# A Perceiver block on one core: cross-attention with a running maximum, query rows on partitions

## The diff under test

Queries now lie on the partitions of the scores, and a step takes one block of 128 queries and one chunk of 512 context rows; there are 16 steps (`NS`), in turns of both blocks. The scores stay in a PSUM bank. VectorE reduces them to a row maximum and keeps a running one; ScalarE takes the exponential from PSUM with the shift as its bias, and the factor (`fade`) by which older sums shrink. TensorE transposes p, ScalarE and VectorE make its high and low parts from PSUM, TensorE weighs, and VectorE adds each step's product into `acc` with the fade. The stored scores and the maximum over all of them are gone, and so are the warming matmuls in self-attention. More expert weights are loaded early (`W1_EARLY` 7 for 5, `W2_EARLY` 4); the rest follows after the last weighing. The tokens are permuted on loading, so that a block of 128 holds the tokens of four experts; the self-attention of both blocks now runs in turns behind the loop, and the experts of group 0 start when block 0 is done.

The diff, cut to its core:

```diff
-    RAW_RING, T_RING, P_RING = 3, 2, 3
-    W1_EARLY = 5
+    RAW_RING, T_RING, C_RING, P_RING = 3, 2, 3, 2
+    W1_EARLY, W2_EARLY = 7, 4
...
+            sp.wait_ge(pv_done, NS)
...
+            load_w1(7)
+            for e in range(W2_EARLY, E):
+                load_w2(e)
...
# TensorE
+            def scores(n):
+                k, t = divmod(n, TT)
+                own_rows = slice(t * P, (t + 1) * P)
+                if n >= 2:
+                    pe.wait_ge(p_ready, n - 1)
+                for c in range(DC):
+                    pe.wait_ge(gH_ready, c + 1)
+                    pe.wait_ge(tH_ready, DC * k + c + 1)
+                    mm(S_bank[n % 2], gH[:, c, own_rows], tH[:, k % T_RING, c], start=(c == 0), stop=False)
+                    pe.wait_ge(gL_ready, c + 1)
+                    mm(S_bank[n % 2], gL[:, c, own_rows], tH[:, k % T_RING, c], start=False, stop=False)
+                    pe.wait_ge(tL_ready, DC * k + c + 1)
+                    last = mm(S_bank[n % 2], gH[:, c, own_rows], tL[:, k % T_RING, c], start=False,
+                              stop=(c == DC - 1))
+                last.then_inc(s_done, 1)
+
+            def turn_p(n):
+                pe.wait_ge(p_ready, n + 1)
+                if n >= 1:
+                    pe.wait_ge(pL_ready, n)
+                for b in range(JB):
+                    last = transpose(turned_p_bank(n)[:, b * P:(b + 1) * P], p_sb[:, n % P_RING, b * P:(b + 1) * P])
+                last.then_inc(pT_done, 1)
+
+            def weigh(n):
+                k, t = divmod(n, TT)
+                if n >= TT:
+                    pe.wait_ge(acc_ready, n - TT + 1)
...
+                for b in range(JB):
+                    mm(A_bank[t][:, 0:D + 2], pH[:, n % P_RING, b * P:(b + 1) * P], cH[:, k % C_RING, b],
+                       start=(b == 0), stop=False)
...
+            scores(0)
+            bias_scores()
+            scores(1)
+            turn_p(0)
+            for n in range(NS):
+                if n + 2 < NS:
+                    scores(n + 2)
+                if n // 2 + 2 < NC:
+                    turn_ctx(n // 2 + 2, n % 2)
...
+                if n + 1 < NS:
+                    turn_p(n + 1)
+                weigh(n)
...
# ScalarE
+            def exps(n):
+                k, t = divmod(n, TT)
+                act.wait_ge(shift_ready, n + 1)
...
+                A(p_sb[:, n % P_RING], S_bank[n % 2], ACT.Exp, bias=shift[:, t, k % 2:k % 2 + 1],
+                  scale=XSCALE).then_inc(p_ready, 1)
+                if k:
+                    A(fade[:, t, k % 2:k % 2 + 1], shift[:, t, (k - 1) % 2:(k - 1) % 2 + 1], ACT.Exp,
+                      bias=shift[:, t, k % 2:k % 2 + 1], scale=-1.0).then_inc(fade_ready, 1)
...
# VectorE
+            def top(n):
+                k, t = divmod(n, TT)
+                dve.wait_ge(s_done, n + 1)
...
+                chain(V.tensor_reduce(highest, S_bank[n % 2], AX.X, ALU.max))
+                chain(V.tensor_scalar(lowest, highest, -XSCALE, own_bias, ALU.mult, ALU.subtract))
+                if k == 0:
+                    V.tensor_scalar(own_shift, lowest, own_bias, None, ALU.add).then_inc(shift_ready, 1)
+                else:
+                    V.scalar_tensor_tensor(own_shift, lowest, own_bias, shift[:, t, (k - 1) % 2:(k - 1) % 2 + 1],
+                                           ALU.add, ALU.min).then_inc(shift_ready, 1)
+
+            def low_p(n):
+                dve.wait_ge(pH_ready, n + 1)
+                V.tensor_tensor(pL[:, n % P_RING], turned_p_bank(n), pH[:, n % P_RING].bitcast(F32),
+                                ALU.subtract).then_inc(pL_ready, 1)
+
+            def gather(n):
...
+                    V.scalar_tensor_tensor(acc[:, t], acc[:, t], fade[:, t, k % 2:k % 2 + 1], A_bank[t][:, 0:D + 2],
+                                           ALU.mult, ALU.add).then_inc(acc_ready, 1)
...
+            for n in range(NS):
+                if n:
+                    gather(n - 1)
+                if n + 2 < NS:
+                    top(n + 2)
+                if n // 2 + 2 < NC:
+                    low_ctx(n // 2 + 2, n % 2)
+                if n + 1 < NS:
+                    low_p(n + 1)
...
```

More of the change, by code:

```diff
@@ L91, in perceiver_block @@
         root = sbuf("root", [P, TT, 5])
-        row_max = sbuf("row_max", [P, TT])
+        qbk_sb = sbuf("qbk_sb", [P, TT])
+        chunk_max = sbuf("chunk_max", [P, 2])
+        neg_max = sbuf("neg_max", [P, 2])
+        shift = sbuf("shift", [P, TT, 2])
+        fade = sbuf("fade", [P, TT, 2])
         inv_sum = sbuf("inv_sum", [P, TT])
@@ new lines, in perceiver_block @@
+        x_nat = rows
+        with ExitStack() as early:
+            raw = sbuf("raw_ctx", [P, RAW_RING, JB, D], F32, early)
+            cH = sbuf("cH", [P, C_RING, JB, D + 2], F32R, early)
+            cL = sbuf("cL", [P, C_RING, JB, D], F32R, early)
+            tH = sbuf("tH", [P, T_RING, DC, CHUNK], F32R, early)
+            tL = sbuf("tL", [P, T_RING, DC, CHUNK], F32R, early)
+            with ExitStack() as first_us:
+                pre = sbuf("prelude", [P, 6, 512], F32, first_us)
+            p_sb = sbuf("p_sb", [P, P_RING, CHUNK], F32, early)
@@ L126, in perceiver_block @@
[L126 to L136, removed]
         def prelude(n):
[L139 removed]
+            return pre[:, n].rearrange("p (a b) -> p a b", a=2)
@@ L176, in perceiver_block @@
[L176 to L182, removed]
+        T_bank, S_bank, A_bank = bank[0:2], bank[2:4], bank[4:6]
@@ new lines, in perceiver_block, with turned_p_bank, own @@
+        prep_bank = bank[7]
+        def turned_p_bank(n):
+            return bank[6] if n < NS - 1 else bank[1]
+        def own(t, n):
+            return bank[4 * t + n]
+        an_bank, xo_bank, x1_bank = ([own(t, n) for t in range(TT)] for n in (0, 1, 0))
+        q_bank, k_bank, v_bank = ([own(t, n) for t in range(TT)] for n in (1, 2, 3))
+        qT_bank, kT_bank = ([own(t, n) for t in range(TT)] for n in (1, 2))
+        a_home = [(1, 2), (0, 3)]
+        at_bank = [[own(t, 1), own(t, 2)] for t in range(TT)]
@@ new lines, in perceiver_block @@
+        y_bank, yn_bank, proj_bank = ([own(t, n) for t in range(TT)] for n in (0, 3, 1))
+        x2_bank, xa_bank, xaT_bank = ([own(t, n) for t in range(TT)] for n in (2, 0, 3))
+        f1_bank = [own(g, n) for g in range(EGN) for n in (1, 2)]
+        hT_bank = [own(g, n) for g in range(EGN) for n in (0, 3)]
+        f2_bank, yT_bank, fin_bank = ([own(g, n) for g in range(EGN)] for n in (1, 2, 0))
+        ld_x, ld_xp, ld_wk, ld_wq, ld_bq, ld_bk, ld_bv, ld_small, ld_rest, ld_nextb, ld_late, stored = (
+            sem(n) for n in ("ld_x", "ld_xp", "ld_wk", "ld_wq", "ld_bq", "ld_bk", "ld_bv", "ld_small", "ld_rest",
+                             "ld_nextb", "ld_late", "stored"))
@@ L267, in _ @@
             sp.dma_start(nextb_sb[:], row(next_b)).then_inc(ld_nextb, 16)
[L268 to L276, removed]
+            tiled = x[0].rearrange("(m t r) d -> m r t d", m=MICRO, t=TT)
+            for m in range(MICRO):
+                sp.dma_start(x_sb[m * MR:(m + 1) * MR], tiled[m]).then_inc(ld_xp, 16)
+            load_w1(0)
+            load_ctx(3)
+            load_w1(1)
+            load_w1(2)
+            load_ctx(4)
+            load_w1(3)
+            load_w2(0)
+            load_ctx(5)
+            load_w2(1)
+            load_w2(2)
+            load_ctx(6)
+            load_w2(3)
+            load_w1(4)
+            load_ctx(7)
+            load_w1(5)
+            load_w1(6)
+            sp.wait_ge(pv_done, NS)
             for g in range(EGN):
@@ L282, in _ @@
                                  ).then_inc(ld_late, 16)
[L283 to L290, removed]
+            load_w1(7)
+            for e in range(W2_EARLY, E):
+                load_w2(e)
             for t in range(TT):
                 sp.wait_ge(out_ready, t + 1)
-                sp.dma_start(out[0, t * P:(t + 1) * P, :], xres[:, t, :]).then_inc(stored, 16)
-            sp.wait_ge(stored, 16 * TT)
+                for m in range(MICRO):
+                    at = m * P + t * MR
+                    sp.dma_start(out[0, at:at + MR, :], xres[m * MR:(m + 1) * MR, t, :]).then_inc(stored, 16)
+            sp.wait_ge(stored, 16 * TT * MICRO)
         @block.gpsimd
@@ L340, in _ @@
                                     pattern=[[QUAD, STRIPS]], channel_multiplier=-1).then_inc(consts, 1)
+            low_rows(2)
             pool.wait_ge(ld_bv, 16)
+            pool.wait_ge(ld_xp, 16 * MICRO)
             for t in range(TT):
                 nc.gpsimd.tensor_tensor(xres[:, t], x_sb[:, t], bias_row[:], ALU.add).then_inc(xbv_ready, 1)
[L344 to L348, removed]
             nc.gpsimd.memset(v2[:], 0.0).then_inc(ones_ready, 1)
@@ L353, in _ @@
                 pool.wait_ge(ones_ready, 2 + par)
[L355 to L366, removed]
+            for k in range(3, NC):
+                low_rows(k)
             power(0, 0)
-            low_p(12)
+            power(1, 0)
```

(264 more changed lines are left out.)

504 lines of the change are left out of this document (150 added, 354 removed).

## What the kernel has to compute

```python
def xattn(q_in, k_v):                      # q_in = layernorm(x), k_v = context
    q = q_in @ Wq + bq                     # 256 x 256
    k = k_v @ Wk + bk                      # 4096 x 256
    v = k_v @ Wv + bv
    sim = q @ k.T * 256 ** -0.5            # 256 x 4096
    return softmax(sim, axis=-1) @ v

x = x + xattn(layernorm(x), ctx)
x = x + self_attn(layernorm(x))            # groups of 64 tokens, 16 heads, causal, rmsnorm on q and k
x = x + ffn(layernorm(x))                  # fixed experts: 8 experts in 2 micro-batches of 16 tokens each,
                                           # gelu(g @ w1[e] + b1[e]) @ w2[e] + b2[e], then gelu(y @ next_w + next_b)
```

## The kernel as it stood

| what | value |
|---|---|
| device time, median of 3 runs (lowest to highest) | 140.62 us (140.05 to 141.26) |
| span of the profiled execution | 139.6 us |
| PE busy | 126.0 us (90%) |
| DVE busy | 89.2 us (64%) |
| ACT busy | 65.4 us (47%) |
| POOL busy | 50.5 us (36%) |
| read from HBM | 25.04 MB, 181 GB/s over the span |

### Profiler output for the unedited kernel

The page is one execution under the profiler, slowest core; times in us unless marked ns, Lnnn a source line. Parts: engine busy times, 40 slices in busy tenths (PEclk is TensorE's granted clock), DMA queues, the critical chain, the costliest instruction groups (busy, mean ns, idle before and its releaser), DMA issues.

```text
span 139.6 us, 2621 instructions
## 1 busy us (share of the span) xinstructions
PE 126.0 (90%) x992; PEld 97.5 (70%) x994; DVE 89.2 (64%) x184; ACT 65.4 (47%) x133; POOL 50.5 (36%) x54
## 2 busy tenths in 40 slices
PE   6389999999878999999769999999989989999990
PEld 2078999899878857888568997986567542446460
DVE  1545557999999987999984624733496352633231
ACT  4026658875777318777762592343524511220011
POOL 6206872546642630788844484001330030000000
PEclk9969999999999999999986999999999999999999
DMA  3999997294891000000022899999999410000002
GB/s 65 307 353 386 337 403 297 90 401 137 282 371 80 0 5 0 0 0 0 27 102 103 221 216 348 410 406 408 408 408 406 187 47 5 0 0 0 5 0 75
DMA packets 8654, 25.46 MB, mean 182 GB/s; under 512 B 1602, under 2 KB 4035, under 8 KB 7619
## 3 DMA queue, kind: packets, MB, share of 16 engines
q1 hardware_dynamic: 8306, 25.04, 49.9%
q10 hardware_dynamic: 272, 0.26, 0.5%
q0 software_dynamic: 64, 0.00, 0.4%
HBM read 25.04 MB, written 0.26 MB: 181 GB/s over the span
## 4 chain that ended last, share of the span: by engine, by line
PE 54%; DVE 30%; issue 6%; ACT 4%; DMA 3%; POOL 1%; DVEq 0%
PE psum L388 11%; DVE scores L1063 9%; PE psum L535 8%; DVE xaT L1038 8%; PE psum L732 5%; PE psum L752 5%; DVE tL L987 3%; DMA x_sb<-in_x 3%; PE psum L393 3%; PE psum L567 3%; PE psum L556 2%; PE psum L630 2%; PE psum L422 2%; PE psum L473 2%; PE psum L470 2%
## 5 line engine op out<-in xcount | busy, mean ns | idle before, releaser
L320 POOL TENSOR_TENSOR cL<-raw_ctx,cH 128x1024 fp32r<-128x1024 f32 x8 | 17.5, 2189 | 19.1 <-ACT cH L811 19.1
L358 POOL TENSOR_TENSOR pL<-scores,pH 128x512 fp32r<-128x512 f32 x14 | 19.6, 1406 | 9.8 <-ACT pH L848 9.8
L1038 DVE TENSOR_TENSOR xaT<-xaT,scores 128x256 f32<-128x256 f32 x30 | 20.1, 728 | 2.5 <-ACT scores L827 2.5
L467 PE MATMUL psum<-gH,tH 128*128 128x256 f32 x64 | 18.9, 296 | 0.0
L470 PE MATMUL psum<-gH,tL 128*128 128x256 f32 x64 | 18.2, 284 | 0.6 <-DVE tL L987 0.6
L1063 DVE TENSOR_TENSOR scores<-scores,wide_a 128x512 f32<-128x512 f32 x16 | 18.3, 1175 | 0.1
L473 PE MATMUL psum<-gL,tH 128*128 128x256 f32 x64 | 18.3, 285 | 0.0
L313 POOL TENSOR_TENSOR root<-base,neg_half 128x1 f32<-128x1 f32 x12 | 6.7, 563 | 30.9 <-DVE base L1109 12.4
L827 ACT ACTIVATE scores<-psum 128x256 f32<-128x256 f32 x32 | 10.5, 385 | 8.9 <-PE psum L473 8.9
L535 PE MATMUL psum<-cH,pH 128*128 128x258 f32 x64 | 14.3, 306 | 0.3 <-ACT pH L848 0.3
L535 PE MATMUL psum<-cH,pL 128*128 128x258 f32 x64 | 14.1, 303 | 0.4 <-POOL pL L358 0.3
(11 more groups left out here) (157 smaller groups left out, 253.3 us busy)
## 6 DMA issues: line engine op xcount, KB each, us to landing
w_early<-in_L_ffn_w SPq DMA_DIRECT2D x5, 1024.0 KB, 7.1
raw_ctx<-in_ctx SPq DMA_DIRECT2D x8, 512.0 KB, 4.7
over_cH<-in_L_ffn_w SPq DMA_DIRECT2D x4, 1024.0 KB, 14.0
over_cL<-in_L_ffn_w SPq DMA_DIRECT2D x4, 1024.0 KB, 16.1
over_scores<-in_L_ffn_w SPq DMA_DIRECT2D x2, 1024.0 KB, 17.7
b_sb<-in_L_ffn_b SPq DMA_DIRECT2D x2, 512.0 KB
over_p<-in_L_ffn_w SPq DMA_DIRECT2D x1, 1024.0 KB, 19.7
wqkv_sb<-in_L_attn_w_qkv SPq DMA_DIRECT2D x1, 768.0 KB, 9.7
```

What stands on the lines that cost most here:

```text
L320: nc.gpsimd.tensor_tensor(cL[:, k], raw[:, k % RAW_RING], cH[:, k, :, 0:D].bitcast(F32), ALU.subtract).then_inc(cL_ready, 1)
L358: nc.gpsimd.tensor_tensor(pL[:, n % P_RING], scores[t][:, k], pH[:, n % P_RING].bitcast(F32), ALU.subtract).then_inc(pL_ready, 1)
L467: mm(dst, tH[:, k % T_RING, c, at], gH[:, c], start=(c == 0 and b == 2 * h), stop=False, skip_group_check=True)
L1038: V.tensor_tensor(top[:, t], top[:, t], blocks, ALU.max).then_inc(top_ready, 1)
```

## A guess before measuring

The prediction took TensorE to set the new loop's pace; 81.5 us to the loop's end, 28.5 to the experts and 21.7 for them made 131.7 of span, about 1 more as device time: 132.5 us, range 126 to 139.

## On the chip

The edit cost 4.2% of the run time.

The changed kernel takes 146.57 us (median of four runs, 145.6 to 148.97), the kernel before 140.79: a ratio of 1.0415, 95% interval 1.035 to 1.048. It is slower by about 5.8 us. The profile of the changed kernel (called after here) was taken of its longest run (148.97 us); the other three have spans of 143.9 to 144.5 us, about 3 us shorter, and their mean time of 146.25 us is 1.039 times the mean of before, 140.72. The mean granted clock is 0.93 to 0.951 in all four.

The account below looks back on a forecast made before the run.

Parts of the forecast that it names:

- the sum: Whole kernel: loop end 81.5, plus 28.5 to the first expert matmul, plus 21.7 of experts, is 131.7 us of span.
- TensorE paces the new loop, which ends near 81.5 us: Loop: TensorE at 3.7 us a step sets the pace, above VectorE's 2.9 and ScalarE's 2.6; end near 81.5 us.
- Ending 10 us earlier is a gain of which only 2 are given back: Loop end near 81.5 against 91.4 us; behind it, 5 us added before the experts and perhaps 3 saved in their tail.
- From the last weighing to the first expert matmul it takes 5 more than the 23.5 us before: Behind the loop: 5 us added, since about 8 us of TensorE work moves there but fills gaps that held warming matmuls.
- The clock as the way to a slower time: Self-attention without warming matmuls: granted clock falls, together with a round-trip-bound loop; about 143 us, chance of slower 0.09.
- a loop of 4.6 us a step: Loop: round trip scores, maximum, exponential, transpose, low part binds a step instead of TensorE; part of the 143 us case.
- Starting group 0's experts early saves 3 us: Expert tail: 24.7 us loses perhaps 3, because group 0 starts once block 0 is done.

## Afterwards

### Why the prediction was wrong

The forecast was 132.5 us and faster; measured were 146.57 us and slower. The main cause of the slower time is TensorE's clock: in the new order both blocks' self-attention runs in turns behind the loop, TensorE waits there for VectorE and ScalarE (busy 4.45 of 7.6 us), and then works for 17 us at a granted clock of 0.50. Short warming matmuls put into those waits (fillers) kept the clock at 1.00 and took 4.4 of the 5.8 us away (142.15 us). With the experts put back into their old order as well it was 140.96 us, 1.0023 [0.998, 1.006] of the kernel before, so that undoing these two takes the whole loss away.

The error of the forecast is larger than the loss, and more than half of it is not the clock. From the last weighing to the end the sum had 50.2 us, 2 more than the 48.2 before. In the profiled executions it was 65.7 us, 60.4 with fillers, and 59.1 with fillers and the old expert order: of the 15.5 us, about 5 are the clock, 1.2 the expert order, and 8.9 work moved out of the weighing that the sum took for a gain.

- **TensorE paces the new loop, which ends near 81.5 us: right.** A step took 3.70 us (3.7 was forecast), and the last weighing ended at 81.47 us. TensorE was busy in all of the 50.92 us from 24.80 to 75.72, and with the turning (transposing) of p, the exponentials, left out the loop was 7.1 us shorter.
- **Ending 10 us earlier is a gain of which only 2 are given back (5 more for self-attention, 3 less for the experts): wrong, and the largest error.** The old end, 91.4 us, contained block 0's self-attention between block 1's weighings. When that work alone was put behind the weighing, with stored scores kept and fillers in the waits, the old weighing ended at 81.58 us, 9.8 earlier, and the rest of the kernel took 10.5 longer. So the 10 us were nearly all work not yet done. The forecast counted that work at 8 us of TensorE, but let gaps swallow 3 of it. The old shift stage did have stalls (TensorE busy 20.81 of 23.5 us), and the new loop has hardly any (63.65 of 64.6); but it pays about 7 us for turning p, and takes 64.5 us against 65.8 for the two old stages.
- **From the last weighing to the first expert matmul it takes 5 more than the 23.5 us before: mis-sized.** With the clock held at 1.00 by fillers it took 31.5 us, 8.0 more. With the fallen clock it was 36.9 us, 13.4 more.
- **The clock as the way to a slower time: named, but put at nothing in the sum, and tied to the wrong condition.** The prediction let it count only together with a loop of 4.6 us a step, and laid it to the missing warming matmuls. Taking those out of the kernel before changed nothing (140.81 us, clock 1.00 in the same part). The kernel before with both blocks' self-attention put behind its weighing, as in the new order, did lose the clock without fillers (0.50 for about 10 us, 143.85 us) and kept it with them (142.44 us). It takes the order and the lack of fillers together; the running maximum isn't needed for it. In all three traces with the fall, TensorE's waits ahead of it were of 0.87, 0.88 and 1.40 us; the kernel before without warming matmuls left as much time open (3.0 of 8.2 us), in waits of at most 0.67 us, and kept 1.00. The Trainium skill, page "TensorE: Matmul & The Clock Gate", section "A second HAM failure mode: psum-queue depth-cycling", tells of a kernel that cycles through PSUM banks, in which frequent short idle times between groups of matmuls made the clock go back and forth between half and full rate. The traces agree in part: short waits stood ahead of the fall, but here the clock fell once and stayed at 0.50 for 10 or 17 us.
- **Starting group 0's experts early saves 3 us: not borne out.** From the first expert matmul to the end it was 28.8 us, of which the second block's own product and turning ahead of its experts are 1.5, against 24.7 before. The two blocks, in turns, finish only 3 us apart, so little starts early, and group 1's chain then ends alone. The old order took 1.2 us less, with intervals that just overlap.

What is left of the change, the running maximum with its layout, the permuted tokens and the weight loading, is worth about 1.5 us by these runs, if anything: with the same self-attention order, fillers and old expert order, it took 140.96 us against 142.44 with stored scores, though those two ran beside different runs of before and their intervals overlap (0.998 to 1.006, 1.005 to 1.019). Putting block 0 behind, with fillers, costs as much (142.44 against 140.9). What stays open is why the clock, once down, came back after 10 us in one kernel and 17 in the other, and which property of the waits makes it fall.

### What to carry to other kernels

When a stage ends earlier, ask what work was in it: subtract from both sides what the change moves out, before counting the difference as a gain. Here work hidden in a stage that was full on TensorE came back in full behind it, and two dependent chains run in turns there left TensorE waiting for other engines, which cost the clock over and above. Price a possible fall of the clock from the row of the stage: 15.81 us of TensorE at half speed are at most 7.9 us lost, and fillers gave 4.4 back here. Try fillers where the waits are; a stage that has kept its clock without them in one order need not do so in another.

### What the runs showed of the hardware

The granted clock fell to 0.50 and stayed there for 17 us although TensorE was busy for 15.81 of them. One program, the changed kernel with the turning of p left out, ran with the fall in three executions (140.2 to 140.6 us; one of them traced, all with a mean clock of 0.92) and, by its mean clock of 0.985, without it in a fourth (134.48 us, not traced): about 6 us between executions of the same instructions. The dense loop of the changed kernel, with TensorE busy for 63.65 of 64.6 us, ran at 1.00 throughout.
